# A four-layer transformer on eight cores: Silu in the fp4 layer instead of Tanh, and every expert's first product in 16-bit halves

**Profiler page.** How to read it: one execution, slowest core, us unless ns; L and a number is a source line. 1 busy time by engine, 2 the same in 40 slices (tenths; PEclk the granted TensorE clock), 3 DMA queues, 4 the chain that set the end, 5 groups by cost and what they waited for, 6 DMA issues and landing times.

```text
span 129.4 us, 2763 instructions; the slowest of 8 cores (128.7 to 129.4 us)
## 1 busy us (share of the span) xinstructions
PE 101.2 (78%) x980; PEld 77.1 (60%) x980; DVE 103.4 (80%) x334; ACT 75.0 (58%) x175; POOL 12.4 (10%) x38
## 2 busy tenths in 40 slices
PE   0154850679899999999997878889988857899992
PEld 0132530446689999999575767788844335355472
DVE  4666698888996899995768799999787997677871
ACT  3258664316599966490689799991464312416440
POOL 6242003004000000001100000000040002204000
PEclk9999999999999999999999999999999999999999
DMA  6799999999000000000000000000000000000001
GB/s 77 172 280 275 338 330 336 335 310 348 33 0 0 0 5 0 0 0 3 5 0 5 0 0 5 0 5 0 5 0 3 0 0 3 0 0 0 0 5 41
DMA packets 3281, 9.44 MB, mean 73 GB/s; under 512 B 500, under 2 KB 1268, under 8 KB 3268
## 3 DMA queue, kind: packets, MB, share of 16 engines
q1 hardware_dynamic: 3268, 9.26, 23.6%
HBM read 9.13 MB, written 0.13 MB: 72 GB/s over the span
## 4 chain that ended last, share of the span: by engine, by line
PE 45%; DVE 33%; ACT 7%; issue 7%; DMA 3%; POOL 2%; SPq 0%; DVEq 0%; ACTq 0%
PE bank L1349 9%; PE bank L1213 5%; PE bank L1199 4%; PE bank L1201 4%; PE bank L1200 3%; DVE experts L1090 3%; DVE experts L1094 3%; PE bank L1359 3%; PE bank L1338 3%; DMA ctx_turned<-ctx_turned_dram 3%; PE bank L1386 2%; POOL rstd L552 2%; DVE stats L766 2%; PE bank L1414 2%; PE bank L1427 2%
## 5 line engine op out<-in xcount | busy, mean ns | idle before, releaser
L657 ACT ACTIVATE hidden<-bank,vectors 128x256 f32<-128x256 f32 x32 | 12.4, 494 | 4.1 <-PE bank L1201 4.1
L1213 PE MATMUL bank<-identity,normed 128*128 128x128 f32 x14 | 4.2, 348 | 11.7 <-DVE normed L899 10.5
L1349 PE MATMUL bank<-experts,hidden 128*128 128x128 f32 x96 | 12.4, 278 | 0.0
L1349 PEld LDWEIGHTS bank<-experts,hidden 128*128 128x128 f32 x96 | 11.7, 192 | 0.1
L1223 PE MATMUL bank<-zeros 128*128 128x512 f16 x42 | 10.8, 379 | 0.6 <-DVE fp_hidden L1130 0.5
L1213 PEld LDWEIGHTS bank<-identity,normed 128*128 128x128 f32 x14 | 2.1, 151 | 14.3 <-issue 6.0
L1094 DVE TENSOR_TENSOR experts<-experts 128x1024 f16<-128x1024 f32 (+1 forms) x9 | 9.7, 1099 | 0.6 <-ACT experts L685 0.6
L550 POOL TENSOR_TENSOR tail_rstd<-tail_var_eps,minus_half 128x2 f32<-128x2 f32 x6 | 4.1, 691 | 50.5 <-DVE tail_var_eps L870 50.5
L678 ACT ACTIVATE experts<-bank 128x512 f32<-128x512 f32 x16 | 8.7, 602 | 0.3 <-PE bank L1386 0.2
L685 ACT CAST experts<-experts 128x1024 f16<-128x1024 f32 (+1 forms) x9 | 8.3, 947 | 0.0
L1386 PE MATMUL bank<-hidden,keysT_hi 64*128 64x128 f16 x128 | 6.6, 217 | 1.4 <-DVE hidden L754 1.4
(11 more groups left out here) (285 smaller groups left out, 314.6 us busy)
## 6 DMA issues: line engine op xcount, KB each, us to landing
experts<-experts_dram SPq DMA_DIRECT2D x8, 512.0 KB, 12.3
weights_stage<-weights_dram SPq DMA_DIRECT2D x3, 512.0 KB, 8.0
weights_stage<-weights_dram SPq DMA_DIRECT2D x1, 832.0 KB, 19.1
weights_stage<-weights_dram SPq DMA_DIRECT2D x1, 640.0 KB, 18.4
fp_weight_rows<-fp_rows_dram SPq DMA_DIRECT2D x1, 576.0 KB, 16.2
weights_stage<-weights_dram SPq DMA_DIRECT2D x1, 424.0 KB, 5.0
weights_stage<-weights_dram SPq DMA_DIRECT2D x1, 196.0 KB, 17.2
bias_rows<-bias_rows_dram SPq DMA_DIRECT2D x1, 131.2 KB
```

The source lines that it names most:

```text
L657: z = a.activation(HF[:, k % NH, i * T:(i + 1) * T], b[:, i * T:(i + 1) * T], ACT.Gelu, bias=VEC[:, m:m + 1], scale=1.0)
L1213: i = nc.tensor.transpose(b[0:rows, n * P:(n + 1) * P], src, IDENT[:, :])
L1349: mm(col(b, j), HF[:, u, h:h + P], w2(k, m), start=m == 0, stop=False)
```

**Starting point.**

| what | value |
|---|---|
| time, median of 3 runs | 131.71 us (131.2 to 132.04) |
| the profiled execution's own time | 131.28 us |
| its span on the slowest core | 129.4 us (cores: 128.7 to 129.4) |
| PE busy | 101.2 us, 78% of the span |
| DVE busy | 103.4 us, 80% |
| ACT busy | 75.0 us, 58% |
| POOL busy | 12.4 us, 10% |
| chain that ended last | PE 45%, DVE 33%, ACT 7%, issue 7%, DMA 3%, POOL 2% |
| ACT table loads | 3, of 1,283 ns each |

**Task.**

```python
x = x + tanh(g_ffn[1]) * L1_ffn(layernorm(x), Wg, W1, b1, W2, b2)
x = x + tanh(g_xattn[2]) * L2_xattn(layernorm(x), ctx, ...)      # 16 heads of 64, clipped softmax
x = x + tanh(g_ffn[2]) * L2_ffn(layernorm(x), w_gate, w_up, w_down)

def L1_ffn(x, Wg, W1, b1, W2, b2):          # 8 experts, 128 -> 512 -> 128
    logits = x @ Wg.T
    topk_logits, topk_idx = top_k(logits, 2)
    w = softmax(topk_logits)                # two logits: exp(l2 - l1), then a sum and a reciprocal
    h = gelu(einsum('th,ehi->tei', x, W1) + b1)
    o = einsum('tei,eih->teh', h, W2) + b2
    return einsum('te,teh->th', gates(w, topk_idx), o)

def L2_ffn(x, w_gate, w_up, w_down):        # 128 -> 352 -> 128
    gate = fp4_linear(x, w_gate)            # fp4_linear: both operands quantised and dequantised
    y = fp4_linear(x, w_up)
    return fp4_linear(silu(gate) * y, w_down)
```

**Change tried.** In layer 2's feed-forward ScalarE computes Silu directly (scale 1/std) and VectorE multiplies the result by `u`: one VectorE operation a tile less, and the factor of one half (with its own small operation in `gate2`) is gone. A dummy Silu after `turn_o` NI-3 and a dummy Exp after `bias3` bring in the tables. In layer 1 all eight experts' first products are done in halves; the normed `x` is turned into halves directly out of the transposition; the weights of experts 0 to 3 are halved ahead of layer 1; a dummy Gelu after `base0` brings in its table; the exponential of layer 1's routing moves from ScalarE to GpSimd as a power of e; the router's product follows h 0 to 2, and is in halves too. The expression for `h`, the orders and the signals follow.

```diff
-WHOLE_TURNS = ("f1", "a2", "f2", "a3")
-
-WHOLE_EXPERTS = 2
+WHOLE_TURNS = ("a2", "f2", "a3")
+
+EARLY_EXPERTS = 3
...
-    o += both("combine0") + [("norm", "f0"), ("piece", 4)] + [("w1", e) for e in (2, 3)] + [("piece_low", 2), ("norm_end", "f0"), ("piece_low", 3)] + turn("f0")
-    o += [("turn_c_low", 0), ("logits0", 0), ("base_x", 0), ("route", "0"), ("piece", 5), ("lora_scale", 0), ("piece_low", 4)] + both("lora") + both("base0")
+    o += both("combine0") + [("norm", "f0"), ("piece", 4)] + [("w1", e) for e in range(EARLY_EXPERTS)] + [("piece_low", 2), ("w1_low", 0), ("norm_end", "f0"), ("piece_low", 3)] + turn("f0")
+    o += [("turn_c_low", 0), ("logits0", 0), ("base_x", 0), ("route", "0"), ("piece", 5), ("w1", EARLY_EXPERTS), ("lora_scale", 0), ("w1_low", 1)] + both("lora") + both("base0") + [("gelu_table", 0)]
...
-    o += [("k_low", 1), ("k_low", 2), ("logits1", 0), ("route", "1"), ("f1_halves", 0), ("h", 0), ("h", 1), ("h", 2), ("k_low", 3), ("w1_low", 2), ("w1_low", 3), ("piece_low", 5)]
+    o += [("h", 0), ("h", 1), ("k_low", 1), ("k_low", 2), ("h", 2), ("logits1", 0), ("k_low", 3), ("w1_low", 2), ("route", "1"), ("w1_low", 3), ("piece_low", 4), ("piece_low", 5)]
...
-    o += [... ("heads", NI - 1), ("turn_o", NI - 3), ("turn_o", NI - 2), ("proj", NI - 3)]
+    o += [... ("heads", NI - 1), ("turn_o", NI - 3), ("silu_table", 0), ("turn_o", NI - 2), ("proj", NI - 3)]
...
-    o += [("gateup2", 1), ("quant_h", (1, 0, 1)), ("m3", 0), ("bias3", 0)]
+    o += [("gateup2", 1), ("quant_h", (1, 0, 1)), ("m3", 0), ("bias3", 0), ("exp_table", 1)]
...
+                if step == "route" and k == "1":
+                    pool.wait_ge(EV["route_diff"], 2)
+                    g.tensor_tensor(RT[:, 1, :], EULER[:, :], RT[:, 0, :], ALU.pow).then_inc(EV["route_exp"], 1)
...
+                if step == "gelu_table":
+                    a.activation(SPARE[:, :], MHALF[:, :], ACT.Gelu)
+                if step == "silu_table":
+                    a.activation(SPARE[:, :], MHALF[:, :], ACT.Silu)
...
-                    a.activation(FM[:, k, 0:I2], b[:, 0:I2], ACT.Tanh, scale=HALVES[:, k, 1:2]).then_inc(EV["tanh2"], 1)
+                    a.activation(FM[:, k, 0:I2], b[:, 0:I2], ACT.Silu, scale=HALVES[:, k, 0:1]).then_inc(EV["silu2"], 1)
...
-                    n = mark(V.tensor_tensor(GATE_RSTD[:, k:k + 1], HALVES[:, k, 0:1], gate(2, 1), ALU.mult))
-                    after(n)
-                    gate2_at[k] = mark(V.tensor_tensor(GATE2[:, k:k + 1], GATE_RSTD[:, k:k + 1], HALVES[:, k, 1:2], ALU.mult))
+                    gate2_at[k] = mark(V.tensor_tensor(GATE2[:, k:k + 1], HALVES[:, k, 0:1], gate(2, 1), ALU.mult))
...
-                    dve.wait_ge(EV["tanh2"], k + 1)
-                    V.scalar_tensor_tensor(FH[:, k, 0:I2], FM[:, k, 0:I2], 1.0, bank("g2", k)[:, 0:I2], ALU.add, ALU.mult).then_inc(EV["g2_used"], 1)
+                    dve.wait_ge(EV["silu2"], k + 1)
                     b = until_filled(dve, "u2", k)
-                    dve.wait_ge(EV["g2_used"], k + 1)
-                    V.tensor_tensor(FH[:, k, 0:I2], FH[:, k, 0:I2], b[:, 0:I2], ALU.mult).then_inc(EV["u2_used"], 1)
+                    V.tensor_tensor(FH[:, k, 0:I2], FM[:, k, 0:I2], b[:, 0:I2], ALU.mult).then_inc(EV["u2_used"], 1)
...
-                        i = mm(b[:, j * E:(j + 1) * E], col(QTF, j), STAGE[:, o:o + E], start=True, stop=True)
+                        i = product(b[:, j * E:(j + 1) * E], *qt(j), wh("L1g"), wl("L1g"))
...
-                        if e < WHOLE_EXPERTS:
-                            z = mm(c, w1(e, m), QTF[:, :], start=True, stop=True)
-                        else:
-                            z = product(c, col(W1H[:, e - WHOLE_EXPERTS, :], m), col(W1L[:, e - WHOLE_EXPERTS, :], m), QTH[:, :], QTL[:, :])
+                        z = product(c, col(W1H[:, e, :], m), col(W1L[:, e, :], m), QTH[:, :], QTL[:, :])
```

More of the change, by code:

```diff
@@ L14 @@
 from contextlib import ExitStack
-from math import exp
+from math import e as BASE_OF_EXP, exp
 import numpy as np
@@ L66 @@
 MAGIC, STEP_AT_ONE = 1.5 * 2.0 ** 22, 2.0 ** 22
-FLOOR_X, FLOOR_H = 3e-15, 1e-17
+FLOOR_X = 3e-15
 VECTORS = {n: i for i, n in enumerate(("ln_l_w", "ln_l_b", "ln_c_w", "ln_c_b", "bq", "bk"))}
@@ L171, in order_of_steps @@
         o += [("turn_o", n - 2)] * (n >= 2) + [("av", n - 1), ("heads", n - 1)] * (n >= 1) + [("proj", n - 3)] * (n >= 3)
-    o += [("av", NI - 2), ("heads", NI - 2), ("proj", NI - 4), ("av", NI - 1), ("add_proj", 0), ("heads", NI - 1), ("turn_o", NI - 3), ("turn_o", NI - 2), ("proj", NI - 3)]
+    o += [("av", NI - 2), ("heads", NI - 2), ("proj", NI - 4), ("av", NI - 1), ("add_proj", 0), ("heads", NI - 1), ("turn_o", NI - 3), ("silu_table", 0), ("turn_o", NI - 2), ("proj", NI - 3)]
     o += [("stats", ("f2", 0)), ("quant_x", (0, 0, 2)), ("turn_o", NI - 1), ("proj", NI - 2), ("proj", NI - 1)]
@@ L243, in tiles_of @@
     if step == "gateup2":
-        return [(("g2", k), ("g2_used", k + 1)), (("u2", k), ("u2_used", k + 1))]
+        return [(("g2", k), ("silu2", k + 1)), (("u2", k), ("u2_used", k + 1))]
     if step == "turn_h":
@@ L344, in flamingo_core @@
         HF = sb("hidden", [P, NH, HU * T], F32)
-        W1H, W1L = (sb(n, [P, E - WHOLE_EXPERTS, I1], F16) for n in ("experts_in_hi", "experts_in_lo"))
+        EULER = sb("base_of_exp", [P, TT], F32)
+        W1H, W1L = (sb(n, [P, E, I1], F16) for n in ("experts_in_hi", "experts_in_lo"))
         WH, WL = sb("weights_hi", [P, SPLIT_COLS], F16), sb("weights_lo", [P, SPLIT_COLS], F16)
@@ L372, in flamingo_core @@
         STAT, MV = sb("stats", [P, TT, 6], F32), sb("mean_var", [P, TT, 2], F32)
-        GATE_RSTD, GATE2 = (sb(n, [P, TT], F32) for n in ("gate_rstd", "gate_rstd2"))
+        GATE2 = sb("gate_rstd", [P, TT], F32)
         RSTD, VAR, CVAR = (sb(n, [P, TT], F32) for n in ("rstd", "var_eps", "ctx_var_eps"))
@@ L414, in flamingo_core @@
         S3, P3 = (HF[:, 4 + i, :].rearrange("p (a b) -> p a b", a=TT) for i in range(2))
-        FH, FM, FHT = (sb(n, [P, TT, I2P], F32) for n in ("fp4_hidden", "fp4_hidden_tanh", "fp4_hidden_turned"))
+        FH, FM, FHT = (sb(n, [P, TT, I2P], F32) for n in ("fp4_hidden", "fp4_hidden_silu", "fp4_hidden_turned"))
         P3T = sb("p3_turned", [P, TT, T], F32)
@@ L434, in flamingo_core @@
             "route_diff", "route_exp", "lora_scaled", "lora_high", "lora_low", "base0_added", "logits1_read",
-            "v_high", "v_low", "k_high", "k_low", "gelu", "expert_added", "last_added", "w1_high", "w1_low", "f1_high", "f1_low",
+            "v_high", "v_low", "k_high", "k_low", "gelu", "expert_added", "last_added", "w1_high", "w1_low",
             "q_high", "q_low", "p_exp", "p_clipped", "p_high", "p_low", "heads_out", "oT_ready", "projected", "proj_added",
[1 row of a table removed]
[1 row of a table added]
             "hT_ready", "down2_added", "k3_ready", "v3_ready", "m3_ready", "bias3_ready", "bq_ready", "s3_biased", "score_max",
@@ L527, in _ @@
             g.memset(PHALF[:, :], 0.5)
+            g.memset(EULER[:, :], BASE_OF_EXP)
             g.memset(FOUR[:, 0:1], 1.0)
@@ L629, in _ @@
                     a.activation(col(TMP2, k), b[:, D:2 * D], ACT.Tanh, scale=0.5).then_inc(EV["gates0_tanh"], 1)
-                if step == "route" and k != "3":
-                    act.wait_ge(EV["route_diff"], {"0": 1, "1": 2}[k])
+                if step == "route" and k == "0":
+                    act.wait_ge(EV["route_diff"], 1)
                     a.activation(RT[:, 1, :], RT[:, 0, :], ACT.Exp).then_inc(EV["route_exp"], 1)
@@ L661, in _ @@
                     act.wait_ge(experts_loaded[k], 16)
[L662 to L665, removed]
+                    a.copy(W1H[:, k, :], EXPERTS[:, k * EXPERT_COLS:k * EXPERT_COLS + I1]).then_inc(EV["w1_high"], 1)
                 if step == "q_high":
@@ L839, in _ @@
                 x_ops[j].insert(0, lambda j=j: V.tensor_scalar(col(Q, j), col(X, j), MV[:, j, 0:1], None, ALU.subtract))
-            hidden_ops = [fp4_tokens(FH[:, j, :], STEP[:, j, :], FMAX[:, j, :], FSCALE[:, j, :], I2P, FLOOR_H) for j in range(TT)]
+            hidden_ops = [fp4_tokens(FH[:, j, :], STEP[:, j, :], FMAX[:, j, :], FSCALE[:, j, :], I2P, FLOOR_X) for j in range(TT)]
             x_op_at, hidden_at = [None] * TT, [None] * TT
@@ L1056, in _ @@
                 if step == "w1_low":
[L1057 to L1062, removed]
+                    dve.wait_ge(EV["w1_high"], k + 1)
+                    V.tensor_tensor(W1L[:, k, :], EXPERTS[:, k * EXPERT_COLS:k * EXPERT_COLS + I1], W1H[:, k, :], ALU.subtract).then_inc(EV["w1_low"], 1)
                 if step == "add_o":
@@ L1275, in _ @@
                     b = until_free(step, 0)
-                    pe.wait_ge(load_done[0], 16)
-                    o = AT["L1g"][0]
+                    until_weights("L1g")
                     for j in range(TT):
-                        pe.wait_ge(EV["qT_whole"], turn_no(("f1", j)))
```

(10 more changed lines are left out.)

**Estimate beforehand.** TensorE was taken to set the pace in layer 1, VectorE in layer 2's feed-forward for the second token tile. The terms 0.7 + 0.6 - 0.6 - 0.1 = 0.6 us less gave 131.1 us, range 130.2 to 132.0.

**Outcome.** The edit hardly moved the run time (-0.47%).

The changed kernel takes 131.04 us against 131.67 us before (medians of 20 runs each); the ratio is 0.9953, with a 95% interval from 0.9940 to 0.9966. That is 0.6 us faster, clear of the noise and inside 1%. One of the 20 runs after took 140.52 us, with a granted clock of 0.83 to 0.85 on the four cores of one die, and the ratio leaves it out.

A forecast was written before the change was run, and what follows sets the result against it.

The forecast's parts named there:

- Layer 1 gives 0.7 us: Start of layer 1: shorter TensorE products save about 1.0 us, router and low-halves wait take back about 0.3 us.
- The Gelu table and the exponential lie off the path: Layer 1: the Gelu table's 1.28 us leave a place where TensorE did not wait for ScalarE, so not counted.
- The halving of experts 0 and 1 lies in waits: Ahead of layer 1: this halving goes into waits of VectorE and ScalarE, so it is not counted.
- The saved product of layer 2 gives 0.6 us for the second token tile: Layer 2's feed-forward, VectorE: the remaining product starts at 99.28 and not 99.90, 0.6 us less; first tile gives nothing.
- The Silu table costs 0.6 us where it stands: End of layer 2's attention: load behind the first late copy makes the last projection and its add 0.6 us later.
- The later Exp table costs perhaps 0.1 us: Layer 2's feed-forward: the load ends about when the next ScalarE operation is wanted, costing perhaps 0.1 us.
- Otherwise nothing: Whole kernel: the sum held no terms beyond 0.7 + 0.6 - 0.6 - 0.1 = 0.6 us less.

**Why the prediction came out right, and which of its steps did not.**

The forecast was 131.1 us, and the kernel takes 131.04 us against 131.67 us (ratio 0.9953, 0.9940 to 0.9966). **The main cause is in layer 1: TensorE sets the pace there, and the first five hidden tiles (half of one expert's hidden layer each; four of them were in float32) take 3.29 us in place of 4.33 us, since a product of 128 by 256 takes 0.33 us as three products of 16-bit halves and took 0.46 us on the average in float32.** The trace gives this share; the products were not run apart from the rest of layer 1's part. With layer 1's part of the change alone the kernel took 130.84 us against 131.62 us. Layer 2's part adds nothing to that: alone it gave 131.74 us against 131.62 us, a difference that its interval (0.9990 to 1.0034) doesn't tell from none, and in the profiled execution it is 0.34 us longer from layer 0's second norm to the last add.

- *Layer 1 gives 0.7 us, 1.0 from the shorter products less 0.3 for the router and for the wait for the low halves.* The sum was near, 0.85 us. The products were sized rightly: 1.04 us less. What they pay was not. The router's product was put down as a cost, and it is a gain of 0.29 us: two float32 products of 8 columns, in four instructions with 0.52 us of weight loads, had TensorE for 0.44 us from start to start, and six in halves take 0.15 us in the middle of a stream of work. (The prediction counted twelve of them; there are six.) The wait for the low halves alone cost 0.48 us, more than the 0.3 us put down for both. Together they take back 0.19 us: two errors that partly cancelled.
- *The Gelu table and the exponential lie off the path.* Right. With these two things alone added to the kernel before, the first Gelu came 1.3 us earlier and the time stayed, 131.55 us against 131.50 us. In the changed kernel, with its shorter products, this was not tried apart.
- *The halving of experts 0 and 1 lies in waits.* Right: from the variance of layer 0's second norm, ahead of the added work, to the transposition in layer 1, behind it, it takes 12.15 us (20.81 to 32.96) and took 12.14 us (20.64 to 32.78).
- *The saved product of layer 2 gives 0.6 us for the second token tile.* Right, but for 0.05 us: the remaining product starts 0.66 us behind ScalarE's operation in place of 1.21 us, 0.55 us less.
- *The Silu table costs 0.6 us where it stands.* Right in kind, 0.77 us in size. ScalarE's third copy ends 0.61 us later against the start of the first, as forecast; the step that failed is that the last projection would follow at the same distance. It waits for the projection before it, which the load has delayed too, and that adds 0.16 us. The proof is the same load moved one step earlier on ScalarE, ahead of the first late copy, into 2.85 us of idle time: 130.33 us, 0.7 us faster than the change as made (0.77 us from the variance to the last add). On the table loads the Trainium skill, page "ScalarE: Activation LUTs", section "What ACT_TABLE_LOAD costs", gives about 1,283 ns for a load and about 1,380 ns for a drain with it. By the first figure, the trace agrees, with 1.28 us in every row; the second is not in these rows, where the load starts 0.02 us behind the copy's end (89.28 + 0.39, to 89.69) and the dummy 0.01 us behind the load's.
- *The later Exp table costs perhaps 0.1 us.* Right: 0.11 us in the trace, and with that load moved behind the absolute values as well 130.17 us against 130.33 us, which the intervals alone don't tell apart.
- *Otherwise nothing.* One loss of 0.17 us was not foreseen; it is told below.

Summed by the terms, the change is -0.85 + 0.77 - 0.55 + 0.11 + 0.17 = -0.35 us. From the variance of layer 0's second norm to the last add, the median of the eight cores went from 106.43 to 106.10 us, -0.33 us, so the terms are complete there to 0.02 us. Layer 1's part alone gives -0.85 us over that stretch and layer 2's +0.34 us; the whole change is 0.18 us worse than their sum, which is the loss of 0.17 us. The timed runs give -0.63 us. Averaged over all cores and runs the span is 0.42 us shorter, and the slowest core's 0.54 us, so about 0.1 us of the timed gain comes from cores that lie closer together and was not traced to a cause: that the forecast of 0.6 us less met the time so closely is in part chance.

**What to carry to other kernels.**

A table load that is put "into a wait" must be put ahead of the first operation that ends the wait, not behind it: look for the idle time on the row of the engine's next operation, and put the load so that it runs during it. Here one step on a list decided over 0.7 us with the same instructions. A product that engines can do in several number formats is priced by the starts of successive instructions at either format, down to the small ones: two float32 products of 8 columns had TensorE for 0.44 us and the same in halves for 0.15 us.

**What the runs showed that was not expected.**

**A gap of 0.17 us that comes only with both parts.** In layer 2's last operations VectorE adds the second token tile right behind a small operation for the first tile's variance. Before, the add starts 0.07 us behind the start of that one (108.61 to 108.68), and after the change 0.24 to 0.25 us behind it. The lines before, and those after:

```profile
108.61 0.15 DVE L870 SCALAR_TENSOR_TENSOR tail_var_eps<-mean_var,one_and_four 128x2 f32<-128x2 f32 x1
108.68 0.34 DVE L1138 SCALAR_TENSOR_TENSOR x<-bank,gate_rstd,x 128x128 f32<-128x128 f32 x1
```

```profile
108.27 0.15 DVE L879 SCALAR_TENSOR_TENSOR tail_var_eps<-mean_var,one_and_four 128x2 f32<-128x2 f32 x1
...
108.52 0.35 DVE L1138 SCALAR_TENSOR_TENSOR x<-bank,gate_rstd,x 128x128 f32<-128x128 f32 x1
```

It is so on all eight cores, and also (0.23 to 0.25 us) on all eight in the kernels with the Silu table, or both tables, moved; with either part of the change alone, and in the kernel before with the Gelu table early, it is 0.07 or 0.08 us on all eight. The instructions around it are the same, and no engine it waits for is late by the profile. What opens the gap was not tried and stays open.

**A dummy isn't free either.** One activation of 2 columns holds ScalarE for another 0.11 us behind its load (90.98 to 91.09), so a load forced early costs 1.4 us of the engine's time and not 1.28 us.
